# First two half blocks of an adjacency product worked on in alternating parts, with loads, checks and decisions reordered

### Which function is being tuned?

```
x = x + gnn(layernorm(x), adj, W, b)           # x: 3327 x 256, adj: 3327 x 3327 of 0 and 1
    gnn: H_ = einsum('nd,hde->hne', H, W); out = einsum('nm,hme->hne', adj, H_) + b
x = x + ffn(layernorm(x))                      # 8 experts, each row takes the best one
    scores = softmax(x @ Wg + bg); idx, sc = top 1
    y = (relu(x @ W1[idx] + b1[idx]) @ W2[idx] + b2[idx]) * sc
```

### What was edited?

Units 0 and 1 are now worked on part by part in turn (part 0 of unit 0, part 0 of unit 1, part 1 of unit 0, ...), each of four parts with its own load and semaphore, and the loads follow that order. x is loaded in five pieces instead of four. The loads of the gate weights and the GNN bias are issued by GpSimd after some of its row work, those of the gate bias and b1 after all of it; its constants are made before the row work. The load of unit 4 is issued before the queue waits for the transposed gate. Between the keep-warm matmuls (12 for 20) and the first flag, TensorE gets eight matmuls of 512 float32 columns on the first piece of x. Flags are summed earlier in a group; ScalarE checks units two ahead; VectorE's statistics, decisions, bias additions and routing are interleaved in another order; the first two gathers are issued before chunk 10's row work instead of after it.

```diff
-X_PIECES = ((0, 4), (4, 8), (8, 14), (14, TILES))
+X_PIECES = ((0, 4), (4, 8), (8, 14), (14, 20), (20, TILES))
...
-FLAGS_AT = 7
-WARM_START = 20
+FLAGS_AT = 5
+WARM_START = 12
...
-    found = [(0, k0, k1, i, i + 1) for i, (k0, k1) in enumerate(FIRST_K)]
-    for u in range(1, CHUNKS):
+    found = [(u, k0, k1, i, i + 1) for i, (k0, k1) in enumerate(FIRST_K) for u in range(2)]
+    for u in range(2, CHUNKS):
...
+def checked(u, i):
+
+    return 2 * i + u + 1 if u < 2 else CHECKS * u + i + 1
...
 # SyncE
             load_x(0)
-            load_first(0)
+            load_first(0, 0)
+            load_first(1, 0)
             load_x(1)
-            load_first(1)
+            load_first(0, 1)
+            load_first(1, 1)
             load_x(2)
-            load_first(2)
-            load_first(3)
-            load_unit(1)
+            for i in range(2, len(FIRST_K)):
+                load_first(0, i)
+                load_first(1, i)
             load_x(3)
-            load_unit(2)
+            (a, z), (a2, z2) = HALVES
+            load_part(2, a, z, s_adj[2][0])
+            load_x(4)
+            load_part(2, a2, z2, s_adj[2][1])
             sp.dma_start(w_sb[:, :, :], w_gnn).then_inc(s_wg, 16)
             load_unit(3)
+            load_unit(4)
 
             sp.wait_ge(s_gateTs, 1)
...
-            for u in range(4, CHUNKS):
+            for u in range(5, CHUNKS):
                 load_unit(u)
...
 # GpSimd
-            pool.dma_start(wg_sb[:, :, :], w_gate).then_inc(s_small, 16)
-            pool.dma_start(bg_sb[:, :, :], b_gate.unsqueeze(0).to_broadcast([P, CT, E])).then_inc(s_small, 16)
-            pool.dma_start(b1_sb[:, :, :], b1).then_inc(s_small, 16)
-            pool.dma_start(b_bc[:, :], b_gnn.to_broadcast([P, D])).then_inc(s_small, 16)
...
+            row_rstds(0)
+            row_rstds(1)
+            low_part(0)
+            for t in range(2, 7):
+                row_rstds(t)
+                low_part(t - 1)
+                if t == 4:
+                    pool.dma_start(wg_sb[:, :, :], w_gate).then_inc(s_gatein, 16)
+            low_part(6)
+            pool.dma_start(b_bc[:, :], b_gnn.to_broadcast([P, D])).then_inc(s_bias, 16)
...
             for c in range(CHUNKS):
+                if c == CHUNKS - 3:
...
+                    for i in range(2):
+                        gather(i, i)
                 pool.wait_ge(s_var2, c + 1)
...
 # ScalarE
             check(0, 0)
             high_part(0)
             high_part(1)
+            check(1, 0)
+            high_part(2)
             check(0, 1)
-            high_part(2)
+            high_part(3)
+            check(1, 1)
...
+            for i in range(CHECKS):
+                check(3, i)
+
+            keep_aggregate(0)
+            check(4, 0)
+            check(4, 1)
+            normalize_x2(0)
+            check(4, 2)
+            check(4, 3)
+            normalize_x2(1)
+            for i in range(CHECKS):
+                check(5, i)
+            for b in range(1, BLOCKS - 1):
...
+                normalize_x2(2 * b)
+                normalize_x2(2 * b + 1)
+                for v in range(u + 2, min(u + 4, CHUNKS)):
+                    for i in range(CHECKS):
+                        check(v, i)
...
 # TensorE
             keep_warm(WARM_START, p_y)
+            pe.wait_ge(s_x[0], 16)
+            for n in range(4):
+                for h in range(2):
+                    lanes = slice(h * P // 2, (h + 1) * P // 2)
+                    nc.tensor.matmul(p_y[lanes, :], ones[:, lanes], x_sb[:, 0:2, :].rearrange("p k d -> p (k d)"), start=True, stop=True)
             flags(0)
...
 # VectorE
             row_stats(0)
             row_stats(1)
             normalize(0)
-            row_stats(2)
             normalize(1)
             decide(0)
+            row_stats(2)
             row_stats(3)
             normalize(2)
             decide(1)
+            normalize(3)
             row_stats(4)
-            normalize(3)
+            decide(2)
...
             finish_sums(1)
             add_b(11)
+            add_b(12)
             finish_shifts(1)
-            add_b(12)
-            router(0, 0, 4)
-            decide(10)
-            router(0, 4, DOTS)
-
+            dve.wait_ge(s_small, SMALL)
+            router(0, 0, 2)
+            decide(12)
+            router(0, 2, DOTS)
```

More of the change, by code:

```diff
@@ L101 @@
 GROUPS = groups()
-GROUPS_TO = [sum(g[0] <= u for g in GROUPS) for u in range(CHUNKS)]
+GROUPS_TO = [max(n for n, g in enumerate(GROUPS) if g[0] == u) + 1 for u in range(CHUNKS)]
+def checked(u, i):
+    return 2 * i + u + 1 if u < 2 else CHECKS * u + i + 1
 assert len(UNITS) == CHUNKS and WIDTHS[-1] == CT * P and TILES % 2 == 0
@@ L292, in build @@
         s_small = sem("small_loaded")
-        s_first = [sem(f"first_adj_loaded{i}") for i in range(len(FIRST_K))]
+        s_first = [[sem(f"first_adj_loaded{u}_{i}") for i in range(len(FIRST_K))] for u in range(2)]
+        s_gatein = sem("w_gate_loaded")
+        s_bias = sem("b_gnn_loaded")
         s_adj = [[sem(f"adj_loaded{i}_{h}") for h in range(2)] for i in range(ADJ_BUFS)]
@@ L362, in build @@
         s_out = [sem(f"rows_scattered{i}") for i in range(FFN_RING)]
-        SMALL = 16 * 4
+        SMALL = 16 * 2
         def wait_adj(eng, u, h):
-            if u == 0:
-                eng.wait_ge(s_first[h], 16)
+            if u < 2:
+                eng.wait_ge(s_first[u][h], 16)
             else:
-                eng.wait_ge(s_adj[u % ADJ_BUFS][h], 16 * (u // ADJ_BUFS + (1 if u % ADJ_BUFS else 0)))
+                eng.wait_ge(s_adj[u % ADJ_BUFS][h], 16 * (u // ADJ_BUFS + (1 if u % ADJ_BUFS == 2 else 0)))
         def used_tiles(eng):
@@ L390, in load_part, with load_first @@
                              adj[2 * b:2 * b + n, :, (k0 + a) * w:(k0 + z) * w].rearrange("u p w -> p u w")).then_inc(loaded, 16)
-            def load_first(i):
-                load_part(0, FIRST_K[i][0], FIRST_K[i][1], s_first[i])
+            def load_first(u, i):
+                load_part(u, FIRST_K[i][0], FIRST_K[i][1], s_first[u][i])
             def load_unit(u):
@@ L465, in _ @@
             chain.mark(pool.memset(rows[:, :, :, D:ROW], 0.0))
[L466 to L484, removed]
             chain.wait()
@@ L501, in _, with row_rstds, low_part @@
                           allow_small_or_imprecise_dtypes=True).then_inc(s_const, 1)
+            pool.wait_ge(s_half, 1)
+            def row_rstds(t):
+                pool.wait_ge(s_var, t + 1)
+                pair = rstd[:, t % AHEAD, :]
+                pool.tensor_tensor(pair, pair, minus_half[:, 0:CT], ALU.pow).then_inc(s_rstd, 1)
+            def low_part(t):
+                pool.wait_ge(s_hi, t + 1)
+                pool.tensor_tensor(parts[:, t * CT:(t + 1) * CT, 1, :], xn_full[:, t * CT:(t + 1) * CT, :],
+                                   parts[:, t * CT:(t + 1) * CT, 0, :], ALU.subtract).then_inc(s_lo, 1)
+            row_rstds(0)
[8 more added lines that the diff above has]
+            pool.dma_start(b_bc[:, :], b_gnn.to_broadcast([P, D])).then_inc(s_bias, 16)
             row_rstds(7)
@@ L508, in _ @@
                 low_part(t)
+            pool.dma_start(bg_sb[:, :, :], b_gate.unsqueeze(0).to_broadcast([P, CT, E])).then_inc(s_small, 16)
+            pool.dma_start(b1_sb[:, :, :], b1).then_inc(s_small, 16)
             pool.memset(score_out[:, :, 1], 0.0).then_inc(s_score, 1)
@@ L539, in _ @@
             for c in range(CHUNKS):
+                if c == CHUNKS - 3:
+                    pool.wait_ge(s_clear, FFN_RING)
+                    pool.wait_ge(s_stored[0], 16 * (EARLY_CHUNKS // 2))
+                    pool.wait_ge(s_stored[1], 16 * (EARLY_CHUNKS // 2))
+                    pool.wait_ge(s_scored[0], 16)
+                    pool.wait_ge(s_small, SMALL)
+                    pool.wait_ge(s_table, 1)
+                    for i in range(FFN_RING):
+                        stage_row_in(i, i)
+                    for i in range(2):
+                        gather(i, i)
                 pool.wait_ge(s_var2, c + 1)
@@ L547, in _ @@
                         pool.memset(g, 0.0).then_inc(s_clear, 1)
[L548 to L557, removed]
                 if c == CHUNKS - 2:
@@ L605, in check @@
                     act.wait_ge(s_flag, GROUPS_TO[u - 2])
-                if CHECKS * u + i >= 1:
-                    act.wait_ge(s_chk, CHECKS * u + i)
+                if checked(u, i) >= 2:
+                    act.wait_ge(s_chk, checked(u, i) - 1)
                 w = CT * P
-                if u == 0:
+                if u < 2:
                     wait_adj(act, u, i)
@@ L666, in _ @@
             high_part(1)
+            check(1, 0)
+            high_part(2)
             check(0, 1)
-            high_part(2)
+            high_part(3)
+            check(1, 1)
+            high_part(4)
             check(0, 2)
-            high_part(3)
+            high_part(5)
+            check(1, 2)
+            high_part(6)
             check(0, 3)
```

(122 more changed lines are left out.)

### What did one profiled run look like?

How to read it: one execution, slowest core, us unless ns; L and a number is a source line. 1 busy time by engine, 2 the same in 40 slices (tenths; PEclk the granted TensorE clock), 3 DMA queues, 4 the chain that set the end, 5 groups by cost and what they waited for, 6 DMA issues and landing times.

```text
span 490.5 us, 7891 instructions
## 1 busy us (share of the span) xinstructions
PE 450.5 (92%) x2033; PEld 278.9 (57%) x2034; DVE 244.2 (50%) x951; ACT 203.0 (41%) x401; POOL 134.2 (27%) x240
## 2 busy tenths in 40 slices
PE   5589795989999999989899999999999999999990
PEld 5134352535444454757666676767676767667670
DVE  2565556756938588564376434343433334343430
ACT  3474637667657497024135922222322222222220
POOL 3463611201103010411232323232424242323320
PEclk9599898999999999989899999999999999999995
DMA  8999791997576756979410100100001010101000
GB/s 202 412 419 386 252 399 49 398 362 271 219 296 217 309 209 209 369 245 426 181 43 25 36 32 24 33 25 19 21 25 32 22 32 22 36 22 33 17 15 6
DMA packets 19162, 77.83 MB, mean 159 GB/s; under 512 B 5776, under 2 KB 7878, under 8 KB 17592
## 3 DMA queue, kind: packets, MB, share of 16 engines
q1 hardware_dynamic: 14872, 66.88, 35.2%
q0 software_dynamic: 4256, 10.49, 7.1%
HBM read 71.42 MB, written 7.53 MB: 161 GB/s over the span
## 4 chain that ended last, share of the span: by engine, by line
PE 78%; DVE 6%; DMA 6%; issue 4%; POOL 3%; ACT 2%; DVEq 0%; SPq 0%; POOLq 0%; ACTq 0%
PE p_agg L799 25%; PE p_agg L973 21%; PE p_y L995 20%; PE p_agg L985 5%; DMA x_sb<-x_rows,row_in 3%; DMA x_sb<-x 2%; PE p_y L840 2%; PE p_T L886 2%; ACT arena L624 1%; POOL arena L475 1%; PE p_T L840 1%; DVE product L1126 1%; DVE stats L1059 1%; POOL rstd L470 1%; DVE stats L1102 1%
## 5 line engine op out<-in xcount | busy, mean ns | idle before, releaser
L799 PE MATMUL p_agg<-arena 128*128 128x512 bf16 (+1 forms) x728 | 163.9, 382 | 9.1 <-POOL arena L475 9.0
L799 PEld LDWEIGHTS p_agg<-arena 128*128 128x128 f16 x728 | 70.1, 98 | 93.9 <-issue 17.4
L995 PE MATMUL p_y<-arena,reuse 128*128 x496 | 117.6, 380 | 0.7 <-issue 0.7
L973 PE MATMUL p_agg<-arena,x_sb 128*128 x256 | 115.2, 592 | 0.0
L995 PEld LDWEIGHTS p_y<-arena,reuse 128*128 128x128 f32 x496 | 91.7, 190 | 24.3 <-issue 14.6
L624 ACT ACTIVATE arena<-arena 128x1536 bf16<-128x1536 uint16 (+3 forms) x52 | 82.5, 1586 | 8.1 <-DMA arena<-adj 7.2
L515 POOL DMA_INDIRECT x_sb<-x_rows,row_in x33 | 34.4, 1044 | 159.7 <-DVE reuse L1412 157.7
L973 PEld LDWEIGHTS p_agg<-arena,x_sb 128*128 128x128 f32 x256 | 46.3, 191 | 45.9 <-issue 45.9
L1407 DVE TENSOR_TENSOR reuse<-p_y,x_sb 128x256 f32<-128x256 f32 x31 | 13.2, 425 | 80.9 <-PE p_y L995 80.1
L737 ACT ACTIVATE reuse<-p_agg,b_now 128x128 f32<-128x128 f32 x124 | 35.4, 368 | 41.4 <-PE p_agg L985 41.4
L1394 DVE COPY reuse<-p_agg 128x512 f32<-128x512 f32 x32 | 22.1, 692 | 59.2 <-PE p_agg L973 59.1
(11 more groups left out here) (156 smaller groups left out, 329.1 us busy)
## 6 DMA issues: line engine op xcount, KB each, us to landing
arena<-adj SPq DMA_DIRECT2D x11, 1792.0 KB, 8.4
arena<-adj SPq DMA_DIRECT2D x11, 1536.0 KB, 11.7
arena<-w_exp SPq DMA_DIRECT2D x8, 2048.0 KB, 11.4
x_rows<-rows POOLq DMA_DIRECT2D x13, 258.0 KB, 4.1
arena<-adj SPq DMA_DIRECT2D x2, 1664.0 KB, 8.5
arena<-adj SPq DMA_DIRECT2D x3, 768.0 KB, 16.3
x_sb<-x SPq DMA_DIRECT2D x1, 1536.0 KB, 27.8
x_sb<-x SPq DMA_DIRECT2D x2, 512.0 KB, 7.9
```

The lines of the kernel that those rows point to most:

```text
L799: last = nc.tensor.matmul(p_agg[b % 2][:, f, 0:WIDTHS[b]], parts[:, k, part, f * P:(f + 1) * P], adj_half[u][:, :, k - k0, :, 1], start=k ...
L973: last = nc.tensor.matmul(p_h[:, n * 512:(n + 1) * 512], fxT[:, k, :], arena[:, bass.ds(at + (k * HID + n * 512), 512)], start=k == 0, sto ...
L995: last = nc.tensor.matmul(p_y[:, 0:D], hT_sb[:, j, :], arena[:, bass.ds(at + (DK * HID + j * D), D)], start=j == 0, stop=j == HB - 1)
```

### How fast was the old version?

| what | before |
|---|---|
| median of 3 runs | 490.94 us (489.37 to 491.24) |
| profiled execution, its own time | 492.36 us |
| profiled execution, its span | 490.5 us |
| TensorE busy | 450.5 us, 92% |
| VectorE, ScalarE, GpSimd busy | 244.2, 203.0, 134.2 us |
| mean granted TensorE clock | 0.965 |
| landing of the second piece of x, from the chain of waits | 13.96 us |
| DMA from 0 to 17 us | 258 GB/s; from 17 to 30 us 421 GB/s |

### Faster or slower?

Change in run time: -1.4%.

| | before | after |
|---|---|---|
| median | 490.56 us (4 runs) | 483.81 us (4 runs, 481.76 to 483.96) |
| ratio | | 0.9855, 95% interval 0.9822 to 0.9889 |
| profiled execution, its own time | 492.36 us | 483.96 us |
| profiled execution, its span | 490.5 us | 482.2 us |
| TensorE busy | 450.5 us, 92% | 448.4 us, 93% |

The change is 6.75 us faster by the medians, where 17 were forecast, and the time lies 0.8 us above the range. The timeline of TensorE in the changed kernel answers to the earlier trace rows: the first flag, the first sums, the longer waits of the adjacency part (the idle time and its releaser stand in brackets), and the first gathered tile.

What follows compares the result with a forecast made beforehand. TensorE was taken to bound the adjacency part from the first sums on. Start 4.2, clock 3, waits 10.7 and gather 2 made 19.9 us; less 3 us for new waits, 17 us remained, giving 474 us, range 468 to 483.

Steps and rivals of the forecast that it cites:

- The change starts TensorE at 13.5 us for 17.75: Start of the adjacency part: deciding ahead of later statistics, with small loads moved, starts the first sums 4.2 us earlier.
- The clock gives back 3 us: First adjacency sums: with TensorE busy just before, some twenty sums no longer run below full speed, 3 us back.
- 512-column sums take 0.215 us each at full clock: Adjacency part: sums run back to back on TensorE at 0.215 us each, 79 in 17.0 us.
- The waits for low parts and checks, 10.7 us, go: Adjacency part: TensorE's waits for GpSimd's low parts, before the flag and for ScalarE's late checks go, together 10.7 us.
- checks two half blocks ahead should remove them: Adjacency part: checking two half blocks ahead removes 6.5 us of TensorE's waits for ScalarE's late checks.
- New waits in reordered queues give back 3 us: VectorE and ScalarE queues: new waits from the reordering cost an estimated 3 us of the gain.
- The earlier gather gives 2 us: First expert tile: of its 3.11 us wait for gathered rows, the gather ahead of a later chunk's work saves 2 us.

### Why the forecast of 474 us missed

The main cause: the change puts the checks of two half blocks in a row into ScalarE's in-order queue, and that takes back most of what it wins. It wins 11.9 us by the start of unit 4 (units are the half blocks, numbered from 0 in the order in which they are summed), where the first two are worked on in turn, and 4.4 us by the earlier gather. In units 4 to 11 it loses 8.3 us. With the order of the checks put back as before, and the flags summed after seven tiles again, these units took 109.2 us for 118.1 and the kernel 474.17 us, ratio 0.9648, against 483.81 us and 0.9855 for the change as made. The flags alone gave 0.7 us of that. That this meets the forecast of 474 us is chance: the forecast was for the kernel with the checks two ahead, and its sum holds 3 us for the clock that are not there.

- *The change starts TensorE at 13.5 us for 17.75.* Right in kind, too small: the first sums start at 11.68 us. By itself the early start is worth nothing: with only the queues' order at the start changed in the kernel before, the sums began at 11.54 us and the time stayed at 489.97 us, ratio 0.9991. So the decision ahead of the later statistics is what starts them, not the small loads that moved. In the change unit 2 starts 8.4 us earlier. That this is because two half blocks give each part of x twice the sums is argued: no run has the alternation without the other changes of the start.
- *The clock gives back 3 us.* Wrong. The first sums did run at a granted clock of 1.00 instead of 0.50, but without the wide matmuls ahead of them eight sums took 3.51 us for 1.97 and the kernel was no slower (482.02 us, ratio 0.9829). The sums started 0.5 us earlier without the wide matmuls, and the rest went into waits of 0.71 and 0.19 us for low parts and decisions, so that by 18.3 us both kernels stood at the same place. Busy time of an engine that then waits was counted as if it lay on the path.
- *512-column sums take 0.215 us each at full clock.* A misreading that changes little: the 79 matmuls counted in 17.0 us hold other matmuls too and some that cross an edge of the stretch. In the changed kernel 24 sums take 5.58 us and eight 1.97, so one more costs 0.226 us. The Trainium skill's "TensorE: Matmul & The Clock Gate", Part 1, gives 215.7 ns from start to start for 512 columns at the full clock; these sums are slower than that, and the measured 0.226 us counts here.
- *The waits for low parts and checks, 10.7 us, go.* This step failed, at "checks two half blocks ahead should remove them": the late checks, 6.5 us of waits before (5.16 and 1.3), are 7.8 us after (1.88, 1.61, three of 0.84 and 1.81). All waits taken together, they shrank in the first four units, behind the first sums, from 9.3 us (0.88, 0.82, 2.46, 5.16) to 6.4 us (0.71, 0.50, 1.72, 1.88, 1.61), and in units 4 to 11 they grew from 1.3 to 8.1 us.
- *New waits in reordered queues give back 3 us.* The place was named rightly and the size was not: units 4 to 11 take 118.1 us for 109.8. Three buffers hold the adjacency, so the second half block that is to be checked ahead cannot be loaded before the one three before it is summed (for unit 7: unit 4 is summed at 91.6 us, the load is issued at 91.67, the checks run from 98.82 to 106.3). ScalarE works in order, so the copy of the finished block's sums, complete at 104.4 us, stood behind these checks, and the projection, the statistics and the next normalisation behind the copy. "Two ahead" was read as earlier, where for half of the checks nothing can be earlier, and everything behind them comes later.
- *The earlier gather gives 2 us.* It gave 4.4: with the gathers put back the kernel took 487.76 us, ratio 0.9945. The prediction counted only part of the wait (2 of 3.11 us) and not the slower sums after it: 24 took 4.24 us for 2.88.

Two changes that took away single waits gave less, 0.7 and 1.5 us by the ratios, both within the intervals. With the flags after seven tiles again (482.16 us) the waits moved to the projections and to the slot table. With one block's sums copied ahead of three checks (480.60 us) the wait of 3.10 us went and units 4 to 11 took 115.5 us for 118.1, but the later waits for checks stayed. The steps hang together in a ring: load, check, copy, sum, and then the load again; only the queue's order as a whole, with the flags, took all of these waits away.

Left open: what paces the third and fourth half blocks, where 5.2 us of waits remain (1.72, 1.88 and 1.61 us), as no run touched them; how much the queue's order gives without the flags; and what the new order of the loads, the five pieces of x and VectorE's new order give each.

### What carries over to other kernels?

Before moving work ahead in an in-order queue, look up when its input can be there at the earliest: with three buffers, work on the unit three ahead of a finished one cannot run before that one is done, and all that stands behind it in the queue waits along. A wait that is gone is only a gain if the next timestamp further on has moved too, so compare the starts of stages, not the waits. And an earlier start of the bounding engine pays only if there is work for it until the next input comes.

### What did the runs show of the hardware?

A small store took long behind large loads that were issued before it on the same queue. In the changed kernel the store of the transposed gate (8 KB) is issued at 41.02 us, behind four adjacency loads issued from 34.63 us; the queue waits for it before it issues the next loads:

```profile
34.63 3.82 SPq L398 DMA_DIRECT2D arena<-adj  x4
41.02 0.35 SPq L430 DMA_DIRECT2D gate_rows<-product  x1
55.17 0.93 SPq L435 DMA_DIRECT2D arena<-gate_rows  x2
```

In the kernel before, with two loads issued from 34.76 us:

```profile
49.60 0.35 SPq L415 DMA_DIRECT2D gate_rows<-product  x1
51.00 0.93 SPq L420 DMA_DIRECT2D arena<-gate_rows  x2
```

From issue to the next step on the queue 14.2 us pass where it was 1.4 us. The store was even issued 8.6 us earlier, and the gate's rows still came 4 us later. That the loads ahead of it hold it up is read from these lines; no run moves that load alone, so neither the cause nor what it costs is isolated; the kernel with the checks as before has the same delay (41.08 to 55.09 us) and is the fastest of all.
